# Experts two steps sooner, one step between their layers, and the last chunk's tail in halves

## The diff under test

The experts begin at step 258 in place of 260, and the second layer of tile j-1 (not j-2) runs in the step of the first layer of tile j. The sums and tanh of all chunks move from step 287 to step `SUMS` = 284. The projections of chunks 0, 1 and 2 run in steps 284, 285 and 287, silu of the four chunks in steps 285 to 288, and the final products and additions of chunks 0 to 2 in steps 286 to 288. Chunk 3 is projected into two banks, and multiplied, added and stored in two halves.

```diff
-MOE0 = at(NG - 1, 8)
+MOE0 = at(NG - 1, 6)
+SUMS = MOE0 + NT + 3
...
-for j in range(NT + 2):
+for j in range(NT + 1):
     MOE_AT.setdefault(MOE0 + j, []).append(("M", j))
...
-PROJECT_AT = {at(NG - 1, NS - 2): 0, at(NG - 1, NS - 1): 1}
+PROJECT_AT = {SUMS: 0, SUMS + 1: 1, SUMS + 3: 2}
+FINAL_AT = {SUMS + 2: 0, SUMS + 3: 1, SUMS + 4: 2}
+FINAL_BANK = (4, 5, 4, 1)
...
-                       (at(NG - 1, 7), "x", 0), (MOE0 + NT + 2, "y", 0)]
-            events += [(EXPERTS + 1 if j < WRING else MOE0 + j - WRING + 3, "experts", j) for j in range(NT)]
+                       (at(NG - 1, 7), "x", 0), (MOE0 + NT + 1, "y", 0)]
+            events += [(EXPERTS + 1 if j < WRING else MOE0 + j - WRING + 2, "experts", j) for j in range(NT)]
...
             for c in range(NC):
-                sp.wait_ge(s_o, c + 1)
-                sp.dma_start(ov[:, 4 * c:4 * c + 4, :], RS[:, 4 * c:4 * c + 4, :]).then_inc(s_out, 16)
-            sp.wait_ge(s_out, 16 * NC)
+                halves = ((4 * c, 4 * c + 4),) if c < NC - 1 else ((4 * c, 4 * c + 2), (4 * c + 2, 4 * c + 4))
+                for h, (a, b) in enumerate(halves):
+                    sp.wait_ge(s_o, c + h + 1)
+                    sp.dma_start(ov[:, a:b, :], RS[:, a:b, :]).then_inc(s_out, 16)
+            sp.wait_ge(s_out, 16 * (NC + 1))
@@ ... ACT: tanh of the sums @@
-                if n == at(NG - 1, NS - 1):
+                if n == SUMS:
                     read(act, ("y", NT - 1))
                     for c in range(NC):
                         act.wait_ge(s_f, c + 1)
@@ ... PE (and DVE, POOL alike): second layer @@
-                if j >= 2:
-                    i = j - 2
+                if j >= 1:
+                    i = j - 1
@@ ... PE: projections left for the end @@
-            for c in (2, 3):
-                pe.wait_ge(s_ex, 2 * N)
-                project_first(c, c - 2)
+            pe.wait_ge(s_ex, 2 * N)
+            project_first(NC - 1, FINAL_BANK[NC - 1])
@@ ... DVE @@
+            def final(c):
+                if c == 0:
+                    dve.wait_ge(s_xr, 32)
+                dve.wait_ge(s_so, c + 1)
+                dve.wait_ge(s_g2, c + 1)
+                dve.tensor_tensor(RS[:, tiles(c), :], PS[:, FINAL_BANK[c], :].rearrange("p (t n) -> p t n", t=BPC),
+                                  TH[:, tiles(c), :], ALU.mult).then_inc(s_rs, 1)
+                dve.wait_ge(s_rs, c + 1)
+                dve.tensor_tensor(RS[:, tiles(c), :], RS[:, tiles(c), :], XR[c // 2][:, tiles(c % 2), :], ALU.add).then_inc(s_o, 1)
@@ ... DVE: residual plus expert output @@
-                if n == at(NG - 1, NS - 1):
+                if n == SUMS:
                     for c in range(NC):
                         dve.wait_ge(s_yl[c], 16)
                         dve.tensor_tensor(XN[:, tiles(c), :], XN[:, tiles(c), :], YN[:, tiles(c), :], ALU.add).then_inc(s_f, 1)
-                if n == N + 1:
-                    silu(0)
-                if n == N + 5:
-                    silu(1)
+                if SUMS < n <= SUMS + NC:
+                    silu(n - SUMS - 1)
+                if n in FINAL_AT:
+                    final(FINAL_AT[n])
@@ ... DVE: the end, all four chunks @@
-            for c in (2, 3):
-                silu(c)
-            dve.wait_ge(s_xr, 32)
-            for c in range(NC):
-                ...
@@ ... DVE: the end, chunk 3 in two halves @@
+            dve.wait_ge(s_g2, NC)
+            c, bank = NC - 1, FINAL_BANK[NC - 1]
+            for h in range(2):
+                dve.wait_ge(s_so, NC + h)
+                t = slice(BPC * c + 2 * h, BPC * c + 2 * h + 2)
+                dve.tensor_tensor(RS[:, t, :], PS[:, bank + h, 2 * h * P:(2 * h + 2) * P].rearrange("p (t n) -> p t n", t=2),
+                                  TH[:, t, :], ALU.mult).then_inc(s_rs, 1)
+            for h in range(2):
+                dve.wait_ge(s_rs, NC + h)
+                t, x = slice(BPC * c + 2 * h, BPC * c + 2 * h + 2), slice(BPC + 2 * h, BPC + 2 * h + 2)
+                dve.tensor_tensor(RS[:, t, :], RS[:, t, :], XR[1][:, x, :], ALU.add).then_inc(s_o, 1)
```

More of the change, by code:

```diff
@@ L243, in bank_uses @@
                     out.append((("up", k), 4, "D"))
-                if k >= 2:
-                    out.append((("y", k - 2), 7, "D"))
+                if k >= 1:
+                    out.append((("y", k - 1), 7, "D"))
             elif (name, k) in [w for ws in FRONT_AT.values() for w in ws]:
@@ L760, in _ @@
                 for w, j in MOE_AT.get(n, ()):
-                    if w == "M" and j >= 2:
-                        i = j - 2
+                    if w == "M" and j >= 1:
+                        i = j - 1
                         if i == 0:
@@ L1108, in project_first @@
                     t = BPC * c + i
-                    last = strips(PS[:, bank, i * P:(i + 1) * P], LNT[:, t * P:(t + 1) * P], WA[:, 3, :])
+                    b = bank + i // 2 if c == NC - 1 else bank
+                    last = strips(PS[:, b, i * P:(i + 1) * P], LNT[:, t * P:(t + 1) * P], WA[:, 3, :])
+                    if i == 1 and c == NC - 1:
+                        last.then_inc(s_so, 1)
                 last.then_inc(s_so, 1)
@@ L1134, in _ @@
                         read(pe, ("up", NT - 1))
-                    else:
-                        pe.wait_ge(s_mr, UNITS * NA)
-                    project_first(c, 4 + c)
-            for c in (2, 3):
-                pe.wait_ge(s_ex, 2 * N)
-                project_first(c, c - 2)
+                    elif c == 1:
+                        pe.wait_ge(s_mr, UNITS * NA)
+                    else:
+                        pe.wait_ge(s_rs, 1)
+                    project_first(c, FINAL_BANK[c])
+            pe.wait_ge(s_ex, 2 * N)
+            project_first(NC - 1, FINAL_BANK[NC - 1])
         @block.vector
@@ L1451, in work @@
                             halve(k + 1)
-                    if k >= 2:
-                        i = k - 2
+                    if k >= 1:
+                        i = k - 1
                         filled(dve, ("y", i))
```

## What the kernel has to compute

```python
xn = layernorm(x)
# branch 1: causal attention, 16 heads of 8
s = (layernorm(attention(xn @ Wq.T, xn @ Wk.T, xn @ Wv.T)) * gamma + beta) @ Wo.T
# branch 2: causal attention with RoPE and 4 shared key/value heads, gate, then top-1 of 8 experts
h  = xn + gated(attention2(rmsnorm(xn))) @ Wo2 + bo
h2 = rmsnorm(h)
e  = argmax(h2 @ Wr + br)
u  = h2 @ W1[e] + b1[e]                      # 128 -> 512
y  = (u[:256] * sigmoid(u[256:])) @ W2[e] + b2[e]
out = x + s * silu(h + y)
```

## Baseline

| what | us |
|---|---|
| median of 3 runs (lowest, highest) | 809.91 (808.75, 810.84) |
| profiled execution, its own time | 805.09 |
| its span | 803.4 |
| PE, ACT, DVE busy in the span | 729.2, 579.5, 558.7 |
| ACT: from one step's exponentials to the next, late step with both expert layers (773.99 from 770.96) | 3.03 |
| the same, late step with one second layer alone (778.44 from 776.23) | 2.21 |
| load of the sorted tokens: issued, and time to landing | 680.14, 8.6 |
| first transposes of these tokens on PE (step 257) | 692.56 |
| values product of step 253, in step 255: start, duration | 687.37, 1.04 |

### Its profile

How to read it: one execution, slowest core, us unless ns; L and a number is a source line. 1 busy time by engine, 2 the same in 40 slices (tenths; PEclk the granted TensorE clock), 3 DMA queues, 4 the chain that set the end, 5 groups by cost and what they waited for, 6 DMA issues and landing times.

```text
span 803.4 us, 28715 instructions
## 1 busy us (share of the span) xinstructions
PE 729.2 (91%) x12293; PEld 335.4 (42%) x12293; DVE 558.7 (70%) x1488; ACT 579.5 (72%) x682; POOL 185.0 (23%) x356
## 2 busy tenths in 40 slices
PE   1388999999999999999999999989999999999994
PEld 1243343434443444444434444443443434466652
DVE  6977345888787777767688777667878667445436
ACT  1177887778777887888778768766777568787882
POOL 4363113101121102110211031010310334225241
PEclk9589999999999999999999999999999779999997
DMA  4222342042030002000300021000000041445423
GB/s 123 61 64 64 123 139 83 2 79 74 6 118 3 3 2 78 3 3 2 113 10 2 3 80 42 2 3 2 3 3 2 16 159 41 112 115 165 151 61 92
DMA packets 33876, 44.29 MB, mean 55 GB/s; under 512 B 6502, under 2 KB 26342, under 8 KB 33750
## 3 DMA queue, kind: packets, MB, share of 16 engines
q1 hardware_dynamic: 32358, 39.62, 16.8%
q0 software_dynamic: 1248, 2.57, 0.9%
q10 hardware_dynamic: 144, 0.27, 0.1%
HBM read 31.88 MB, written 10.24 MB: 52 GB/s over the span
## 4 chain that ended last, share of the span: by engine, by line
PE 72%; DVE 16%; ACT 5%; issue 5%; DMA 1%; POOL 0%; POOLq 0%; DVEq 0%; ACTq 0%
PE PS L1000 25%; PE PS L978 22%; PE PS L948 14%; PE PS L907 7%; ACT PR L881 5%; DVE MP L1304 4%; DVE PS L1301 2%; PE PS L1010 1%; DVE KA L1225 1%; DVE OT L1324 1%; DMA XN<-in_x 1%; DVE QA L1205 0%; DVE KA L1187 0%; DVE HS L1215 0%; PE PS L1097 0%
## 5 line engine op out<-in xcount | busy, mean ns | idle before, releaser
L881 ACT ACTIVATE PR<-PS 128x1024 f32<-128x1024 f32 (+1 forms) x576 | 531.1, 976 | 126.6 <-PE PS L978 123.9
L978 PE MATMUL PS<-QA,KA 74*32 74x512 bf16 (+3 forms) x5120 | 336.3, 353 | 8.9 <-ACT PR L881 8.3
L1304 DVE TENSOR_REDUCE MP<-PS 128x1 f32<-128x512 f32 x384 | 255.4, 690 | 81.3 <-PE PS L948 80.2
L1000 PE MATMUL PS<-PR,VA 128*18 128x512 f32 (+3 forms) x2560 | 289.5, 535 | 1.4 <-POOL PR L703 0.9
L948 PE MATMUL PS<-KA,QA 72*32 72x512 bf16 (+3 forms) x2560 | 231.2, 354 | 13.0 <-DVE MP L1304 6.8
L703 POOL TENSOR_SCALAR_AFFINE_SELECT PR<-PR 128x256 f32<-128x256 f32 x256 | 103.1, 420 | 447.1 <-ACT PR L881 441.2
L978 PEld LDWEIGHTS PS<-QA,KA 74*32 74x32 bf16 x5120 | 129.3, 97 | 167.5 <-ACT PR L881 74.8
L1301 DVE CUSTOM_DVE_ANT_0 PS<-PS,CON 128x128 f32<-128x128 f32 (+3 forms) x256 | 124.2, 503 | 45.2 <-PE PS L948 42.2
L948 PEld LDWEIGHTS PS<-KA,QA 72*32 72x32 bf16 x2560 | 70.4, 95 | 134.6 <-DVE MP L1304 54.3
L1000 PEld LDWEIGHTS PS<-PR,VA 128*18 128x18 f32 x2560 | 72.3, 99 | 52.5 <-issue 15.4
L1301 DVE DVE_READ_ACCUMULATOR2_ANT MP<- 128x1 f32 x256 | 36.3, 142 | 0.0
(11 more groups left out here) (170 smaller groups left out, 377.8 us busy)
## 6 DMA issues: line engine op xcount, KB each, us to landing
QA<-q_parts SPq DMA_DIRECT2D x96, 96.0 KB
QA<-in_W SPq DMA_DIRECT2D x16, 450.0 KB, 3.3
KA<-k_parts SPq DMA_DIRECT2D x48, 96.0 KB
KA<-in_W SPq DMA_DIRECT2D x7, 450.0 KB
q_parts<-QA SPq DMA_DIRECT2D x4, 384.0 KB, 2.6
q_parts<-KA SPq DMA_DIRECT2D x4, 384.0 KB, 3.8
expert_tokens<-ZERO SPq DMA_DIRECT2D x1, 1483.5 KB, 10.8
QA<-expert_tokens SPq DMA_DIRECT2D x1, 1483.5 KB, 8.6
```

Source lines behind the costliest of these rows:

```text
L881: act.activation(PR[:, (2 * n + p) % RING, :, 0:w], PS[:, 2 * p:2 * p + 2, 0:w], ACT.Exp)\
L978: last = pe.matmul(PS[r:r + STRIP, hh, start:start + CH - q0], KA[0:ROWS, b, kb // BPC, 0 if ffn else hh, key:key + STRIP], QA[0:ROWS, b, ...
L1000: last = pe.matmul(PS[STRIP * hh:STRIP * hh + 2 * VW, 6, q0:CH], VA[:, slot % 2, kb, hh, VW * (1 - place):VW * (3 - place)], PR[:, (2 * n ...
L1304: dve.reduce_max(top, bank, AX).then_inc(s_mr, 1)
```

## Forecast, written ahead of the run

The end was taken as set by the last exponentials, the last values product and chunk 3's serial tail. From 809.9, -3.2 us of tail and +4.0 us of ACT stall and expert terms gave about 810.7 us, range 807.2 to 813.0.

## Timing with the edit

Run time went up by 0.65%.

| | us |
|---|---|
| after, median of 20 runs (lowest, highest) | 811.41 (809.22, 816.80) |
| before, median of 20 runs (lowest, highest) | 806.82 (804.10, 810.84) |
| ratio, with its 95% interval | 1.0065 (1.0049 to 1.0081) |
| profiled execution after: own time, span | 811.73, 810.0 |

A forecast was written before the change was run, and what follows sets the result against it.

The forecast's parts named there:

- The tail: Behind the last exponentials, chunk 3's serial normalise, project, multiply, store: the sooner start takes work out, -3.2 us in sum.
- the stretch with the experts: Expert steps: +0.5 us for first token transposes beside a landing load, +0.4 us for one more fully loaded expert step.
- The stall: ACT meets the tanh of the sums between the exponentials of steps 284 and 285: taken as +3.1 us.
- 9.95 us from the start of the last scatter to the end of the last tanh: Chain of scatter landing, load, sum and tanh, read from the kernel before and claimed unchanged.
- The loss of 3.6 us: ACT's loss where it paces the end, after step 284's exponentials, about 6.3 us behind the last scatter's start.
- part comes back: The 0.91 us gap before the last exponentials (at 783.12) shrinks, since projections fill the stall; 3.6 us becomes +3.1 us.
- VectorE's copy of the last values product: In the tail: the copy starts at 787.75 after the product's end at 786.26, DVE being in the sums; 1.4 us go.
- one chunk in place of two to project and four to finish: In the tail: chunk 3 alone, in halves, needs half PE's projection time and two short DVE pairs; 1.5 us estimated gain.
- a half store: At the end of the tail: storing a half adds about 0.3 us to the gain.
- waiting on the load of the sorted tokens: First token transposes would come at about 688.4, beside a load landing at 688.8: +0.5 us.
- one more step with both expert layers in place of two with one layer: Expert steps: one more fully loaded step for two half loaded ones, +0.4 us.
- The strongest way to the other side: Sums ready when ACT reaches them; stall shrinks from 3.6 to 2.5 us or less, tail gain larger; then about 807.4 us.

## Looking back

### Why the prediction was half right

**The main cause of the outcome.** The full change is 0.65% slower (1.0065, interval 1.0049 to 1.0081). The main cause is ScalarE standing still among the last exponentials: it meets the tanh of the summed expert outputs in program order, and these sums wait for the scatter and the reload. From the exponentials of step 284 (of 288) to the last ones the full change takes 12.29 us, the kernel before, run again, 8.17: 4.1 us. The tail behind gives back 3.3 us, and the stretch with the experts costs another 3.3. The new end by itself shows the first: a kernel with the full change but the old start, beside one with the one-step spacing alone (a tile's second layer one step behind its first), takes 3.3 us more in this stretch, wins nothing behind it, and is 0.47% slower than the kernel before, where the spacing alone is at 0.09% (interval -0.11 to 0.29%). With the last scatter one step nearer to the sums (the two-step spacing put back into the full change) the distance between the exponentials of steps 284 and 285 grew from 5.94 to 8.79 us. Moving the waiting work did not win the time back: with the sums three steps later the kernel took 812.66 us, with the tanh spread over four steps 811.68, beside 811.41 for the full change.

**The stall, forecast at 3.1 us net, measured 4.1.** The mechanism was right: 9.95 us from the start of the last scatter to the end of the last tanh were taken over unchanged, and the profile after has 9.94 (777.99 to 787.93; the kernel before, run again, has 10.32). The loss of 3.6 us came too: the exponentials of steps 284 and 285 stand 5.94 us apart, 3.5 more than the 2.41 of the kernel before, run again. The step that missed is "part comes back". It was argued that the gap of 0.91 us ahead of the last exponentials would shrink. It was 1.11 us (0.55 in the kernel before, run again), and from step 285 on 0.6 us were added (6.35 and 5.76). TensorE stood idle for 2.24 us in the stall, and from 789.8 to 793.0 us, just behind it, its granted clock was 0.50. The windows view, before run again, then after (the last row is a part of the one above it):

```profile
776.76:784.93 8.17, 7.42 (x156) 3.80 (x152) 0.98 (x2) 6.91 (x9) 4.52 (x9) 1.00 0.30 83
784.93:804.00 19.07, 6.93 (x124) 5.00 (x116) 13.33 (x31) 3.31 (x5) 1.94 (x3) 0.77 0.30 86
```

```profile
781.90:794.19 12.29, 9.75 (x176) 4.79 (x172) 8.08 (x12) 9.31 (x12) 3.70 (x7) 0.86 0.45 128
794.19:810.00 15.81, 5.84 (x96) 3.85 (x88) 6.58 (x22) 0.78 (x2) 1.45 (x2) 0.68 0.12 33
789.82:793.04 3.22, 3.22 (x40) 1.38 (x44) 2.80 (x5) 1.88 (x2) 2.65 (x5) 0.50 0.29 83
```

The values products in this low stretch took TensorE 1.93 us for eight matmuls, where the kernel before, run again, has 1.03, and the scores of the last step 0.98 us in place of 0.61:

```profile
790.64 1.93 PE L1006 MATMUL PS<-PR,VA 128*18 128x512 f32 x8
```

The page "TensorE: Matmul & The Clock Gate" of the Trainium skill says in Part 1 that the throttled state is the default and that activity releases it. This trace agrees: the clock fell to the lower of its two levels (1.2 GHz) behind 2.24 us of idle time and was back (0.99 from 793.0 to 796.5 us) behind a stretch in which TensorE was busy throughout. But the same pause does not always bring it: with the old start put back TensorE stood idle for 2.32 us in the stall, and the clock was 1.00 for the 5 us behind it. The 3.3 us that the new end costs there are the stall without the clock.

ScalarE waits there with ready work behind the tanh: the scores of step 285 were done at 784.93, and their exponentials began at 787.84. The page "PSUM — Partial Sum Buffer" of the Trainium skill calls the ScalarE queue strict FIFO (Engine vs sequencer instructions); the 2.9 us agree.

**The tail, forecast at -3.2 us, measured -3.3.** The tail is all that stands behind the last exponentials. Its gain was forecast as 1.4 us for VectorE's copy of the last values product, which no longer waits for the sums, 1.5 for one chunk in place of two to project and four to finish, and 0.3 for a half store, and came as 1.5 (the copy follows the values product by 0.13 us, where it was 1.59), 1.2 (from the last transposes to the last addition 5.13 us in place of 6.37) and 0.3 (the half store). Another 0.4 came from the power of -0.5 on GpSimd, 1.04 us in place of 1.41, with no silu of VectorE beside it.

**The stretch with the experts, forecast at +0.9 us, measured +3.3.** This is the time from the exponentials of step 255 to those of step 284. The term was mis-sized, and it is the largest part of why the sum came out at +0.8 where 4.6 to 5.2 us were measured. It held 0.5 us for waiting on the load of the sorted tokens; 0.17 is left by step 258 (7.27 us from step 255, where the kernel before has 7.10). It held 0.4 us for one more step with both expert layers in place of two with one layer, and that is what failed, by two things.

First, the steps with both layers are longer than was taken. Steps 260 and 261, which carried one first layer each in 5.71 us, carry both layers in 7.13: +1.4 us. The forecast took 3.03 us for a step with both layers from one trace; in all other traces, one of the kernel before among them, most of these last about 3.5, and there TensorE's first-layer results are signalled 0.4 to 0.9 us late (in 11 of 23 tiles of the kernel before when run again, in 14 of the full change, by the semaphore events of the traces). How much of the 3.3 us is due to late signals is not shown: no trace of the full change is without them.

Second, and not thought of: the earlier start moves the transposes of the last sorted tokens into step 275, where TensorE has transposes of a finished attention chunk in the same PSUM bank, and step 275 takes 4.99 us in place of 3.76. This +1.2 us stands in all six kernels with the earlier start and in none of the four without it.

Each early move costs time up to step 284 alone as well: 1.9 us for the start, 2.1 us for the spacing. Alone each earns it back at once, mostly by the 1.5 us that the copy had waited for the sums (the kernel before with the earlier start alone has a ratio of 1.0006, with the one-step spacing alone 1.0009). Together they can earn that 1.5 us only once.

**The strongest way to the other side**, ScalarE finding the sums ready and the stall at 2.5 us or less, did not come about: the stall was 3.5 us. With the tanh spread over four steps most of the stall was gone and the stretch to the last exponentials 3.5 us shorter; 1.4 us of it went to VectorE's silu and final products ahead of the last chunk's copy, and no gain shows in the medians (811.68 and 811.41 us). With the sums three steps later, 5.8 us were lost behind the exponentials. In each of the three places that were tried, the work that hangs on the reload stood in the way either of the last exponentials or of the last chunk's copy and normalisation. An order with VectorE's silu and final products of chunks 0 to 2 behind the last chunk's normalisation, sums late, was not run.

**The time and the range.** 810.7 us (807.2 to 813.0) holds the measured 811.41, but partly by luck of the base: the three runs of the kernel before known then had a median of 809.91 us, and twenty have 806.82. As a change, the forecast of +0.8 us was too small by about four, and slower by over 0.3%, which came, had been given 0.24. So the number fell into the range with two of its three terms too small, the stall's and the experts'.

**What stays open.** What makes the first layer's completion late. It was absent in one execution of the kernel before, profiled first, and there in nine others of all kernels. It does not hang on which half of the hidden buffer is read (811.44 us, same pitch), and it is there at either start and either spacing; which tiles it hits does move with them. The profile models a matmul's end, so it is also open whether the result or only its signal is late. Nor is it shown why the clock fell behind the pause in the full change and not behind the same pause with the old start.

### What to carry to other kernels

Before work is moved forward in an in-order queue, follow what it waits for, not only what it costs: here 2.5 us of tanh brought a 4 us pause, since the tanh waited for a scatter and a reload, and TensorE's clock fell behind the pause. When part of a fixed schedule is shifted against the rest, look at each step for two works that now meet: here two sets of transposes in one PSUM bank cost 1.2 us. When two moves aim at the same idle time, run each alone first: earlier start and closer spacing each paid for themselves with the same 1.5 us, which can be had only once. A pitch that is read from one execution may be that execution's; a second profile of the unchanged kernel showed 3.5 us in place of 3.03, and could have been taken before anything was changed.

### What the hardware showed

- A first layer's matmuls may be recorded as ended and their signal come 0.4 to 0.9 us later, on TensorE at full clock (1.00). In the full change they end at 769.00 by the timeline and ScalarE's tanh starts at 769.85, in the kernel before 773.02 and 773.14:

```profile
767.92 1.08 PE L913 MATMUL PS<-KA,QA 128*32 128x128 f32 x32
...
769.85 0.62 ACT L874 ACTIVATE FC<-PS,HB 128x128 f32<-128x128 f32 x2 [1.06 <-issue]
```

```profile
771.97 1.05 PE L907 MATMUL PS<-KA 128*32 128x128 f32 x32
...
773.14 0.63 ACT L868 ACTIVATE FC<-PS,HB 128x128 f32<-128x128 f32 x2 [0.24 <-issue]
```

  The profile gives "issue" as the reason, since it models a matmul's end; the engine that waits shows it. The second layer's signal can be late as well: in step 260 of the full change the two layers' matmuls are recorded as ended at 698.63 and 699.06, and by the semaphore events of the trace their signals come at 699.55 and 699.71.
- The clock low near 640 us comes and goes. From 632 to 652 us the kernel before ran at half clock in the profile shown first (0.50) and at full clock when run again (1.00). The first took 5.9 us more up to step 255, the second 6.5 us more behind it, with late completions, so that the two spans are 803.4 and 804.0 us. The trace of the one-step spacing alone has both, half clock from 634 to 651 us and late completions, so neither is shown to stand for the other.
- Matmuls of different 32-column strips are recorded as starting out of program order. Behind the expert work of step 276 of the full change the first two score matmuls start at 759.04, ahead of the last two matmuls of the second layer, which stand before them in the program and start at 759.12 and 759.15.
- The scatter landed 2.22 us after its issue for 64 KB. The four loads of 256 KB took 4.0 us each from issue to landing in the kernel before, in the median, and 4.5 when it was run again. The page "DMA: Bandwidth & Descriptors" of the Trainium skill gives a fixed 2.0 us and 436 KB per us (Anatomy of one DMA), an estimate of 2.15 us for the scatter, which agrees.
